# Seven block products for eight in the first layer of a mixture of experts

**Profiler page.** One profiled execution on the slowest core, in us unless ns is written; L12 is line 12 of the kernel. 1 busy time (PEld: TensorE's weight loads), 2 busy tenths in 40 slices (PEclk: granted clock), 3 DMA queues, 4 the chain that ended last, 5 costly groups with the idle time before them and its releaser, 6 DMA issues.

```text
span 2543.6 us, 37668 instructions
## 1 busy us (share of the span) xinstructions
PE 2444.5 (96%) x13377; PEld 1993.8 (78%) x13377; DVE 937.9 (37%) x2102; ACT 1043.0 (41%) x2019; POOL 570.3 (22%) x872
## 2 busy tenths in 40 slices
PE   6999989999679999999999999999999999999998
PEld 3666656666358998898899889889988988898897
DVE  3677767766433142133114222412321241133111
ACT  3666656666333243234234323423432342343222
POOL 2355545555520111111011111101111100110000
PEclk8999999999779999999999999999999999999999
DMA  9443434433142142124014212411331131133101
GB/s 208 142 153 113 150 111 139 152 115 101 67 138 71 29 135 53 26 71 103 23 34 125 59 29 54 110 34 34 108 76 25 43 116 43 30 96 71 17 9 17
DMA packets 181070, 205.40 MB, mean 81 GB/s; under 512 B 36592, under 2 KB 103952, under 8 KB 180880
## 3 DMA queue, kind: packets, MB, share of 16 engines
q1 hardware_dynamic: 157632, 160.19, 20.8%
q0 software_dynamic: 22192, 42.15, 9.3%
q10 hardware_dynamic: 1056, 0.52, 0.1%
HBM read 142.86 MB, written 59.98 MB: 80 GB/s over the span
## 4 chain that ended last, share of the span: by engine, by line
PE 71%; DMA 0%; POOL 0%; issue 0%; ACT 0%; DVE 0%; DVEq 0%; ACTq 0%
PE h_ps L67 12%; PE h_ps L69 12%; PE h_ps L68 12%; PE y_ps L69 12%; PE y_ps L68 12%; PE y_ps L67 11%; PE t_ps L1237 1%; DMA y_sb<-xn_table,take 0%; POOL out_rows L1122 0%; POOL y_sb L1097 0%; DMA take<-slot_table 0%; ACT y_sb L1147 0%; DVE y_sb L1201 0%; DVE xT_lo L1183 0%; ACT xT_hi L1134 0%
## 5 line engine op out<-in xcount | busy, mean ns | idle before, releaser
L1166 ACT ACTIVATE h<-h_ps,b1T 128x384 f32<-128x384 f32 (+1 forms) x384 | 237.0, 617 | 1170.7 <-PE h_ps L69 1170.7
L1215 DVE TENSOR_TENSOR h_lo<-h,h_hi 128x384 fp32r<-128x384 f32 (+1 forms) x384 | 232.1, 605 | 1284.8 <-ACT h_hi L1167 1284.8
L67 PE MATMUL h_ps<-xT_hi,w_lo 128*128 128x384 f32 (+1 forms) x1536 | 546.0, 355 | 4.5 <-issue 3.2
L69 PE MATMUL h_ps<-xT_hi,w_hi 128*128 128x384 f32 (+1 forms) x1536 | 546.0, 355 | 0.0
L68 PE MATMUL h_ps<-xT_lo,w_hi 128*128 128x384 f32 (+1 forms) x1536 | 544.3, 354 | 0.0
L67 PE MATMUL y_ps<-w_hi,h_lo 128*128 128x512 f32 x1280 | 505.3, 395 | 0.0
L69 PE MATMUL y_ps<-w_hi,h_hi 128*128 128x512 f32 x1280 | 503.3, 393 | 0.0
L68 PE MATMUL y_ps<-w_lo,h_hi 128*128 128x512 f32 x1280 | 502.2, 392 | 0.0
L1122 POOL DMA_INDIRECT out_rows<-y_sb,give x80 | 131.7, 1646 | 883.7 <-ACT y_sb L1147 866.7
L67 PEld LDWEIGHTS h_ps<-xT_hi,w_lo 128*128 128x128 f32 x1536 | 289.2, 188 | 38.2 <-issue 5.4
L68 PEld LDWEIGHTS h_ps<-xT_lo,w_hi 128*128 128x128 f32 x1536 | 289.1, 188 | 30.9
(11 more groups left out here) (122 smaller groups left out, 2306.5 us busy)
## 6 DMA issues: line engine op xcount, KB each, us to landing
staged<-in_w SPq DMA_DIRECT2D x256, 256.0 KB, 3.0
ctx_sb<-in_ctx SPq DMA_DIRECT2D x16, 1024.0 KB, 6.3
x_again<-in_x SPq DMA_DIRECT2D x64, 256.0 KB, 3.3
out_rows<-x SPq DMA_DIRECT2D x64, 256.0 KB
xn_table<-xn SPq DMA_DIRECT2D x64, 256.0 KB, 2.4
x_sb<-in_x SPq DMA_DIRECT2D x15, 1024.0 KB
out_rows<-zeros SPq DMA_DIRECT2D x10, 256.0 KB, 4.3
xn_table<-zeros SPq DMA_DIRECT2D x10, 256.0 KB, 4.4
```

The costliest lines, as they stand in the source:

```text
L67: nc.tensor.matmul(out, w_lo, x_hi, start=start, stop=False)
L69: return nc.tensor.matmul(out, w_hi, x_hi, start=False, stop=stop)
L1166: nc.scalar.activation(h[:, g % 2, 0:n], h_ps[:, g % 2, 0:n], ACT.Relu, bias=bias)
L1215: nc.vector.tensor_tensor(h_lo[:, g % 2, 0:n], h[:, g % 2, 0:n], h_hi[:, g % 2, 0:n].bitcast(F32), ALU.subtract).then_inc(h_lo_set, 1)
```

**Starting point.**

| what | value |
|---|---|
| profiled execution, its own time | 2545.34 us |
| its span | 2543.6 us |
| PE busy / weight loads (PEld) | 2444.5 us (96%) / 1993.8 us (78%) |
| VectorE / ScalarE / GpSimd busy | 937.9 / 1043.0 / 570.3 us |
| PE share of the chain that ended last | 71%, nearly all of it `h_ps` and `y_ps` |
| mean granted clock of TensorE | 0.982 of full |
| mean DMA traffic | 81 GB/s |

**Task.**

```python
idx = buf[:, :C]                                   # 8 experts x 1280 slots
xin = x_pad[idx]                                   # 1280 x 512 per expert
h = jax.nn.relu(jnp.einsum('ecd,edh->ech', xin, w1) + b1[:, None, :])    # 512 -> 2048
out = jnp.einsum('ech,ehd->ecd', h, w2) + b2[:, None, :]                 # 2048 -> 512
out = out * jnp.where(valid, tok_w, 0.0)[:, :, None]
final = jnp.zeros((S + 1, d), xf.dtype).at[idx.reshape(-1)].add(out.reshape(-1, d))[:S]
```

**Modification.** The first layer of two neighbouring hidden blocks (256 values) on a block of 640 slots is taken as a 2 x 2 block product: the weights in halves of the 512 rows and of the 256 columns, the slots in halves of 320. Strassen's product in Winograd's form makes it from seven block products, each of 2 row blocks x 3 matmuls of 320 columns. GpSimd forms the weight sums S1 to S4 for each pair and the slot sums T1 to T4 for each block (VectorE for the first), from fp32 values ahead of the split. Products that share a partial sum add into the same PSUM bank, and ScalarE and VectorE copy and add the partial results between them. An expert is now worked in two blocks of 640 slots, not three, and both layers' weights are fetched, summed and split again for each block, double buffered. The second layer keeps its 512-column matmuls; its five tiles stand between the seven products of the next pair. The expert loop is unrolled.

```diff
+HALF = 320
+BT = 5
+NB = E * CT // BT
+PAIRS = NF // 2
+UNITS2 = NB * PAIRS
+PRODUCTS = 7
+def strassen_product(nc, out, w_hi, w_lo, x_hi, x_lo, start):
+    for c in range(2):
+        nc.tensor.matmul(out, w_lo[:, c], x_hi[:, c], start=start and c == 0, stop=False, skip_group_check=not start)
+        nc.tensor.matmul(out, w_hi[:, c], x_lo[:, c], start=False, stop=False, skip_group_check=not start)
+        last = nc.tensor.matmul(out, w_hi[:, c], x_hi[:, c], start=False, stop=c == 1, skip_group_check=not start)
+    return last
...
-        BLOCKS = [(0, 4), (4, 7), (7, 10)]
...
-        w_hi = sb("w_hi", [P, NF, 2 * D], F32R)
-        w_lo = sb("w_lo", [P, NF, 2 * D], F32R)
...
+        A21, A22, S1, S2, S3, S4, A11, A12 = range(8)
+        B11, B21, B22, T1, T2, T3, T4 = range(7)
...
+        w1_raw = sb("w1_raw", [P, 2, 8, 2, P])
+        w2_raw = sb("w2_raw", [P, 2, 2, D])
+        w1_hi = sb("w1_hi", [P, 2, 7, 2, P], F32R)
+        w1_lo = sb("w1_lo", [P, 2, 7, 2, P], F32R)
...
+        t_raw = sb("t_raw", [P, 4, 2, HALF])
+        x_hi = sb("x_hi", [P, 2, 7, 2, HALF], F32R)
+        x_lo = sb("x_lo", [P, 2, 7, 2, HALF], F32R)
+        m1 = sb("m1", [P, HALF])
+        u2 = sb("u2", [P, HALF])
+        u4 = sb("u4", [P, HALF])
+        c_sb = sb("c_sb", [P, 2, 2, 2, HALF])
...
+        bank_x = ps("bank_x", [P, D])
+        bank_y = ps("bank_y", [P, D])
+        bank_z = ps("bank_z", [P, D])
+        y_ps = ps("y2_ps", [P, BT, D])
...
+        M1, M2, M6, M7, M5, M3, M4 = range(1, 8)
...
+        SPLITS = {3: (B11,), 4: (B21,), 5: (T2,), 6: (T3, T1), 7: (B22, T4)}
+        X_ORDER = (B11, B21, T2, T3, T1, B22, T4)
...
+            for n in range(UNITS2):
+                k, p = of_unit(n)
+                if n + 2 < UNITS2:
+                    stage_w1(n + 2)
+                    stage_w2(n + 2)
...
+            def make_s(n):
+                w = w1_raw[:, n % 2]
+                pool.wait_ge(w1_in[n % 2], (n // 2 + 1) * 32)
+                nc.gpsimd.tensor_tensor(w[:, S1], w[:, A21], w[:, A22], ALU.add).then_inc(s_made, 1)
+                nc.gpsimd.tensor_tensor(w[:, S3], w[:, A11], w[:, A21], ALU.subtract).then_inc(s_made, 1)
+                pool.wait_ge(s_made, 4 * n - 3)
+                nc.gpsimd.tensor_tensor(w[:, S2], w[:, S1], w[:, A11], ALU.subtract).then_inc(s_made, 1)
+                pool.wait_ge(s_made, 4 * n - 1)
+                nc.gpsimd.tensor_tensor(w[:, S4], w[:, A12], w[:, S2], ALU.subtract).then_inc(s_made, 1)
...
+            make_s(1)
+            for n in range(UNITS2):
+                k, p = of_unit(n)
+                if n + 2 < UNITS2:
+                    make_s(n + 2)
+                g = turns_in(n)
+                if g is not None and g + 2 < NB * BT:
+                    gather(g + 2)
+                if p == 5 and k + 1 < NB:
+                    make_t(k + 1)
+                if p == 1 and k > 0:
+                    scatter_block(k - 1)
...
+                if n > 0:
+                    h_high_first(n - 1)
+                act.wait_ge(made, PRODUCTS * n + M1)
+                since(act, c11_set, n)
+                nc.scalar.activation(m1[:], bank_x[:, 0:HALF], ACT.Identity, bias=bias(n, 0)).then_inc(m1_set, 1)
+                if n > 0:
+                    h_high_last(n - 1)
+                if n + 1 < UNITS2:
+                    w1_high(n + 1)
+                act.wait_ge(made, PRODUCTS * n + M6)
+                since(act, c21_set, n)
+                nc.scalar.activation(u2[:], bank_x[:, 0:HALF], ACT.Identity, bias=bias(n, 1)).then_inc(u2_set, 1)
+                w2_high(n)
+                g = turns_in(n)
+                if g is not None:
+                    x_out(g)
+                act.wait_ge(made, PRODUCTS * n + M5)
+                since(act, c22_set, n)
+                nc.scalar.activation(u4[:], bank_x[:, 0:HALF], ACT.Identity, bias=bias(n, 1)).then_inc(u4_set, 1)
+                if k + 1 < NB:
+                    for o in SPLITS.get(p, ()):
+                        x_high(k + 1, o)
+                if p == 1 and k > 0:
+                    weigh_block(k - 1)
+                act.wait_ge(made, PRODUCTS * n + M3)
+                since(act, h_lo_set, 2 * (n - 1))
+                nc.scalar.activation(c_sb[:, n % 2, 1, 0], bank_x[:, 0:HALF], ACT.Identity, bias=bias(n, 0))\
+                    .then_inc(c12_set, 1)
...
+                k, p = of_unit(n)
+                if n > 0:
+                    h_low(n - 1, 0)
+                dve.wait_ge(made, PRODUCTS * n + M2)
+                dve.wait_ge(m1_set, n + 1)
+                nc.vector.tensor_tensor(c_sb[:, n % 2, 0, 0], bank_y[:, 0:HALF], m1[:], ALU.add).then_inc(c11_set, 1)
+                if n > 0:
+                    h_low(n - 1, 1)
+                if n + 1 < UNITS2:
+                    w1_low(n + 1)
+                if p == 1 and k > 0:
+                    bias_tile(k - 1, BT - 1)
+                w2_low(n)
+                if p == 0 and k > 0:
+                    bias_tile(k - 1, 0)
+                dve.wait_ge(made, PRODUCTS * n + M7)
+                dve.wait_ge(u4_set, n + 1)
+                nc.vector.tensor_tensor(c_sb[:, n % 2, 1, 1], bank_z[:, 0:HALF], u4[:], ALU.add).then_inc(c22_set, 1)
+                if k + 1 < NB:
+                    for o in SPLITS.get(p, ()):
+                        x_low(k + 1, o)
+                if p == 0 and k > 0:
+                    for i in range(1, BT - 1):
+                        bias_tile(k - 1, i)
+                dve.wait_ge(made, PRODUCTS * n + M4)
+                dve.wait_ge(u2_set, n + 1)
+                nc.vector.tensor_tensor(c_sb[:, n % 2, 0, 1], bank_z[:, 0:HALF], u2[:], ALU.add).then_inc(c21_set, 1)
...
+            def first_layer(n, w, x, bank, start):
+                k, p = of_unit(n)
+                if p == 0:
+                    pe.wait_ge(x_lo_set, k * 7 + X_ORDER.index(x) + 1)
+                strassen_product(nc, bank[:, 0:HALF], w1_hi[:, n % 2, w - A22], w1_lo[:, n % 2, w - A22],
+                                 x_hi[:, k % 2, x], x_lo[:, k % 2, x], start).then_inc(made, 1)
+            def second_layer(n, i):
+                k, p = of_unit(n)
+                pe.wait_ge(h_lo_set, 2 * n + (1 if i < 2 else 2))
+                if i == 0:
+                    pe.wait_ge(w2_lo_set, n + 1)
+                if p == 0:
+                    since(pe, y_set, (k - 1) * BT + i + 1)
+                t = slice(i * P, (i + 1) * P)
+                for f in range(2):
+                    last = product(nc, y_ps[:, i], h_hi[:, f, t], h_lo[:, f, t], w2_hi[:, n % 2, f], w2_lo[:, n % 2, f],
+                                   p == 0 and f == 0, p == PAIRS - 1 and f == 1)
+                last.then_inc(stepped, 1)
...
+                pe.wait_ge(w1_lo_set, n + 1)
+                since(pe, c12_set, n)
+                first_layer(n, A11, B11, bank_x, True)
+                since(pe, c11_set, n)
+                g = turns_in(n - 1) if n > 0 else None
+                if g is not None:
+                    pe.wait_ge(x_raw_set, g + 1)
+                first_layer(n, A12, B21, bank_y, True)
+                if n > 0:
+                    second_layer(n - 1, 0)
+                pe.wait_ge(m1_set, n + 1)
+                first_layer(n, S2, T2, bank_x, False)
+                since(pe, c21_set, n)
+                first_layer(n, S3, T3, bank_z, True)
+                if turns_in(n) is not None:
+                    pe.wait_ge(c11_set, n + 1)
+                    turn(turns_in(n))
+                if n > 0:
+                    second_layer(n - 1, 1)
+                pe.wait_ge(u2_set, n + 1)
+                first_layer(n, S1, T1, bank_x, False)
+                if n > 0:
+                    second_layer(n - 1, 2)
+                    second_layer(n - 1, 3)
+                pe.wait_ge(u4_set, n + 1)
+                first_layer(n, S4, B22, bank_x, False)
+                pe.wait_ge(c22_set, n + 1)
+                first_layer(n, A22, T4, bank_z, False)
+                if n > 0:
+                    second_layer(n - 1, 4)
+            for i in range(BT):
+                second_layer(UNITS2 - 1, i)
```

More of the change, by code:

```diff
@@ L977, in expert_phase @@
         b2_in = sem("b2_in")
[L978 to L982, removed]
+        take_in = [sem(f"take_in{i}") for i in range(2)]
+        give_in = [sem(f"give_in{i}") for i in range(2)]
+        w1_in = [sem(f"w1_in{i}") for i in range(2)]
+        w2_in = [sem(f"w2_in{i}") for i in range(2)]
+        s0_made = sem("s0_made")
+        s_made = sem("s_made")
@@ L983, in expert_phase @@
+        w1_hi_set = sem("w1_hi_set")
+        w1_lo_set = sem("w1_lo_set")
+        w2_hi_set = sem("w2_hi_set")
+        w2_lo_set = sem("w2_lo_set")
+        first_in = [sem(f"first_in{i}") for i in range(BT)]
         gathered = [sem(f"gathered{i}") for i in range(2)]
-        first_in = [sem(f"first_in{i}") for i in range(EARLY)]
         x_turned = sem("x_turned")
[L986 to L989, removed]
+        x_raw_set = sem("x_raw_set")
```

(227 more changed lines are left out.)

197 lines of the change are left out of this document (122 added, 75 removed).

**Outcome.** Change in run time: -3.6%.

The changed kernel took 2453.08 us, the median of 4 runs (2444.36 to 2454.32), beside 2541.93 us of the kernel before on the same chip: a ratio of 0.9641, 95% interval [0.9617, 0.9665]. That is 88.9 us less. The profiled execution took 2453.43 us, with a span of 2451.5 us.

A forecast was written before the change was run, and what follows sets the result against it. The expert phase was taken as bound by TensorE, matmuls times their spacing. 2542 us less 95 us for the first layer plus 17 us of unhidden start, end and waits was summed to 2464 us, range 2442 to 2505.

The forecast's parts named there:

- strongest rival: First layer: weight loads no closer than 0.176 us, so shorter matmuls gain nothing; 946 us, total 2609 us; slower overall 0.11.
- shorter stream of columns: First layer: 5376 matmuls of 320 columns, 0.149 us each if columns still bind; 95 us less.
- The first layer: First layer on TensorE: 896 us before, 801 us after at 0.149 us per 320-column matmul, 95 us less.
- The costs outside the stream: Start, end and small waits of TensorE: not hidden, together about 17 us.
- longer start: Before the first pair: five tiles, sums and splits with no second layer to fill it, about 10 us.
- The other engines' work is hidden: Sums, splits and copies on other engines: expected to stay hidden, VectorE 7 us per pair against 13 us on PE.
- chain of add, high part and low part: Last product to second layer's first tile: some 2.2 us, covered by one tile and two products, about 3 us.
- VectorE's load: VectorE per pair: about 5,900 elements per partition at 1.2 ns each, 7 us.
- plain fp32 matmuls of 128 columns: Evidence against the 0.176 us floor: 16 such matmuls with own loads in 1.95 us, about 0.11 us apart.

**Why the prediction was right, and where it was off.**

The prediction was 2464 us (2442 to 2505), from 2542 us; 2453.08 us was measured. Direction and cause held; three of its sizes were off, and so was the level that its strongest rival named.

- **The main cause is the shorter stream of columns.** With one product added back in each pair, eight in all and everything else of the change kept, the first layer streams as many columns as in the kernel before. That took 2564.36 us, 111.3 us more than with seven and 0.9% more than the kernel before. So the gain of 88.9 us is what the missing eighth product saves, less about 21 us that the rest of the change costs.
- **The first layer was mis-sized at both ends.** The prediction put it at 896 us before and, with 0.149 us for a matmul of 320 columns, at 801 us after, 95 us less. The trace of after shows 0.146 to 0.147 us, and 5376 x 0.1465 is 788 us, 13 us less than forecast. The 896 us took the second layer's 0.231 us for a matmul of 512 columns; the first layer's own stand 0.227 us apart in the trace of before, which makes 889 us. So by the distances the layer became 101 us shorter, 6 us more than forecast, and that it is no more is luck: two errors partly cancel.
- **The costs outside the stream were put too high, which errs to the same side.** The prediction allowed 17 us for a longer start, the end and small waits. TensorE's waits from the first product on come to 6.8 us, nearly all in the first pair and behind the last product; in the 1670 us between them it waited 0.2 us. Against these stand 3.2 us of idle time at the turns of the expert loop, which the unrolled kernel no longer has and which the prediction left out. The first product started 3.4 us later than before; in four edited kernels whose code is the same up to there it came anywhere between 719.8 and 731.4 us, so what the longer start costs, put at about 10 us, is not settled. As the two traces stand, that is 7 us, 10 us less than allowed. The sizes together make 94 us for the forecast 78. The two profiled spans differ by 92.1 us and the medians by 88.9 us; the 2 us and the 3 us between these are not attributed.
- **The other engines' work is hidden, as was said, but by order rather than by spare capacity.** The prediction set a chain of add, high part and low part of 2.2 us against 3 us of TensorE work. The trace shows 2.2 us, ending 0.6 us before TensorE loads the result as weights. With one tile of the second layer, 1.37 us of TensorE work, moved out of that gap, the kernel took 2574.89 us: 121.8 us were lost, more than the whole gain, with the same instructions.
- **VectorE's load was sized too low, with no effect.** The prediction took 1.2 ns an element and 7 us per pair. VectorE was busy 8.3 us of a pair's 13.3 us. In part that is GpSimd, whose sums hold it up: with the weight sums cut to 2 elements VectorE's busy time fell from 1500.5 to 1448.0 us, 0.4 us a pair, and the time stayed the same at 2454.17 us. Another 0.3 us or so is in the three adds of a pair that read PSUM, which take 0.49 us for 320 elements, 1.5 ns each.
- **The rival of a floor for the weight load had the mechanism right and the level wrong.** It said that weight loads cannot be spaced closer than matmuls of 384 columns are, so that shorter matmuls gain nothing. It put the floor at the 0.176 us of 384 columns and the time at 2609 us. The 0.146 us of the trace refutes that level. But there is a floor: with an eighth product of only 128 columns per matmul the time was 2539.18 us, 0.112 us for each added matmul, where columns alone would have cost 0.065 us. Against the rival the prediction set plain fp32 matmuls of 128 columns that stand 0.11 us apart in the trace of before. By itself that showed only that the floor is no higher; in the same trace matmuls of 8 columns, each with its own weights, stand as far apart, so it is the floor itself.

**What to carry to other kernels.**

Where TensorE's matmuls stand back to back, arithmetic taken out of the stream is time taken out, even when VectorE's busy time rises by 60% and GpSimd's more than doubles: here one product in eight of the first layer was worth 111 us. The bounds are two. A product cut smaller stops paying when its matmuls reach the weight load's 0.11 us, and each hand-over needs enough other TensorE work behind it, which is to be counted in the instruction order rather than read from busy shares.

**What the runs showed that was not expected.**

VectorE and GpSimd do not share time evenly here when both work on SBUF; one holds the other up. In after, while GpSimd forms the slot sums, the timeline of these two engines reads (start us, duration us):

```profile
1547.06 3.35 POOL L1163 TENSOR_TENSOR t_raw<-x_raw 128x640 f32<-128x640 f32 x1
...
1548.90 2.59 DVE L1325 TENSOR_TENSOR w_lo<-w_raw,w_hi 128x1024 fp32r<-128x1024 f32 x1
...
1550.49 2.43 POOL L1165 TENSOR_TENSOR t_raw<-x_raw,t_raw 128x640 f32<-128x640 f32 x1
```

The split that takes 1.22 us alone takes 2.59 us, and it ends 1.08 us after GpSimd's sum (1547.06 + 3.35 = 1550.41, and 1551.49). So it is in the whole trace: all 62 of the 128 splits that took longer than 1.25 us began during a GpSimd sum, and each ended 1.08 to 1.09 us after that sum did, however long the sum still ran. The split's work is held back until the sum is done. The sum's own 3.35 us hold a delay of the same kind, as it began during the split of VectorE before this one; its shortest time is 1.58 us. The reverse stands in the run with the cut sums:

```profile
1514.18 1.21 DVE L1325 TENSOR_TENSOR w_lo<-w_raw,w_hi 128x1024 fp32r<-128x1024 f32 x1
1514.28 1.18 POOL L1150 TENSOR_TENSOR w_raw<-w_raw 128x2 f32<-128x2 f32 x1
...
1515.41 0.19 POOL L1152 TENSOR_TENSOR w_raw<-w_raw 128x2 f32<-128x2 f32 x1
```

An instruction of GpSimd on 2 elements takes 1.18 us beside VectorE's split and 0.19 us right after it. The Trainium skill, "SBUF — State Buffer", section "Who interferes with whom", says that a VectorE instruction with two SBUF inputs contends with a GpSimd instruction that reads SBUF, that the lock on the ports they share is exclusive, and that the order of issue decides who blocks. These rows agree: the one that started second, VectorE's at 1548.90 and GpSimd's at 1514.28, is the one that took longer.
